# The product that makes the shifted q goes round the banks of the maxima instead of the score banks, and VectorE copies it out instead of ScalarE

## The chip, the cores and the metric

One core of one Trainium2 chip runs the whole kernel. The metric is the device time of one execution in microseconds (us), the median of several runs. The inputs are float32 throughout.

## What is computed

One transformer block on 2048 rows of 128 values: a modulated layer norm, attention with 16 heads of 8 dimensions with rotary embedding, a residual sum, a second norm and a mixture of 8 experts. Only attention bears on the change.

```
q = (x @ Wq.T + bq).reshape(B, N, H, d).transpose(0, 2, 1, 3)     # H = 16 heads, d = 8, N = 2048
q, k = _rope(q, k)
scores = jnp.einsum('bhnd,bhmd->bhnm', q, k) / jnp.sqrt(d)
attn = jax.nn.softmax(scores, axis=-1)
out = jnp.einsum('bhnm,bhmd->bhnd', attn, v)
...
logits = x @ gate_w.T ; top 2 of 8 experts by softmax ; out += expert(x) of both
```

## The kernel before

Attention is cut into 32 units: `NCH` = 4 chunks of 512 queries by `NP` = 8 pairs of heads. `QP` holds q of a pair (one head in partitions 0 to 63, the other in 64 to 127), `KR` and `K0` the keys, `VV` the values.

The scores are computed twice. The first time, a **fill** (`fill(f)`, line 624) puts the scores of 128 queries with 512 keys, both heads, into two PSUM banks of `MB`, which has four banks and so two places for fills in turn. VectorE takes their maxima in one reduction (`top_of(f)`, line 1206). There are `FILLS` = 16 fills in a unit. `negmax(w)` (line 1213) makes the negated maxima of unit w, GpSimd splits them into four bf16 parts in `SHIFT` (`split(w)`, lines 1443 to 1451), and `shift_rows(w)` (lines 651 and 653) makes q with the negated maxima in extra rows: one product of q with the identity, 512 columns, and four of 128 columns that add the parts. This is "the product" in what follows. A copy by ScalarE, `shift_out(w)` (line 974), brings it from its bank to `QS`.

The second time, **scores** (`score(v, s, j)`, line 641) are products of the keys with `QS`, so they come out with the maximum already taken off. Each goes to one of the three banks of `EB`, and ScalarE takes its exponential into `PR` (line 1015). `weigh` (line 668) multiplies `PR` by `VV` into `XB`; ones in `VV` give the sums of the softmax.

A unit has `STEPS` = 8 steps of two key tiles, four scores each (j = 0 to 3; even j in the upper half of the array's rows, odd j in the lower half, so that a pair runs side by side). The engines' programs are written out by hand, and every engine works through its own in order. In step (v, s) TensorE does: an item, if there is one; score 3 of the step before; score 0; two fills of a later unit; one product into a bank that is about to be overwritten, if the item is no expert product (`keep_clock`, line 605); scores 1 and 2; then `weigh` of the step before. Items are the product for the next unit in step `SHIFT_STEP` = 7 and, for the chunk behind, small steps of the projection, the routing and the experts.

`Ring` gives the items and scores their places in the three `EB` banks in the order in which TensorE comes to them; who takes place n waits until place n - 3 was read (`ring_taken`). Fill f waits until the reduction of fill f - 2 is done (`max_taken`), and the reduction until the fill is there (`max_full`). VectorE's program is the 16 reductions of a unit in order, with `negmax` behind the last and a few small operations of the chunk behind in between. SyncE loads a new q with `next_q(v)` when all fills of unit v and its product have been made.

Of the kernel before, what the change touches and what calls it, by code (L numbers as in the profile page):

```python
# [13 lines left out]
P = 128  # L14
# [15 lines left out]
UNITS = NCH * NP  # L30
# [67 lines left out]
def item_at(v, s):  # L98

    c, r = behind(v)  # L100
    if s == SHIFT_STEP and v + 1 < UNITS:
        return "shift", v + 1
    if c < 0:
        return None
    for name, at in (("wo", WO_AT), ("xt", XT_AT), ("lg", LG_AT), ("mt", MT_AT)):
        if (r, s) == at:
            return name, c
    return ("y", TPC * c + Y_AT.index((r, s))) if (r, s) in Y_AT and c < NCH - 2 else None
# [6 lines left out]
class Ring:  # L115
# [4 lines left out]
    def __init__(self):  # L120
        self.bank, self.place, self.before = {}, {}, {}
        self.add(("shift", 0))
        for v in range(UNITS):
            for s in range(STEPS):
                if item_at(v, s):
                    self.add(item_at(v, s))
                if (v, s) != (0, 0):
                    self.add(("score", *step_before(v, s), 3))
                for j in range(3):
                    self.add(("score", v, s, j))  # L130
        self.add(("score", UNITS - 1, STEPS - 1, 3))
# [6 lines left out]

SHIFT_STEP = 7


def build(nc, x, weights, rope, fills, w_up, w_down, out):
# [8 lines left out]
    with ExitStack() as ctx:  # L151
# [164 lines left out]
        def _(sp):  # L316
# [95 lines left out]
            def next_q(v):  # L412

                sp.wait_ge(max_full, FILLS * (v + 1))
                sp.wait_ge(ring_full, ring.place["shift", v] + 1)
                load_q(v + NP)
# [63 lines left out]
        def _(pe):  # L480
# [126 lines left out]
            def fill(f):  # L607

                w, i = divmod(f, FILLS)
                n, t = divmod(i, TPC)  # L610
                p = w % NP
                if f == 1:
                    pe.wait_ge(v_done, 2)
                if w == 0 and t == 0:
                    pe.wait_ge(pick_out, 2 + n)
                if w > 0 and i == 0:
                    pe.wait_ge(q_loaded[p], Q_LOADS * (w // NP + (1 if p else 0)))
                    if w < NP:
                        pe.wait_ge(k_loaded[p], K_LOADS)
                if f >= 2:  # L620
                    pe.wait_ge(max_taken, f - 1)
                for a in range(2):
                    at = slice(HALF * a, HALF * a + K_MAXIMA)
                    mm = nc.tensor.matmul(MB[:, 2 * (f % 2) + a, :], QP[at, p, t * P:(t + 1) * P],  # L624
                                          keys(p)[at, n * CW:(n + 1) * CW], start=True, stop=True)
                mm.then_inc(max_full, 1)
# [6 lines left out]
            def score(v, s, j):  # L633

                e, a = divmod(j, 2)
                tile = 2 * s + e
                at = slice(HALF * a, HALF * a + K_SCORE)
                if s == 0 and j == 0:
                    pe.wait_ge(ring_taken, ring.place["shift", v] + 1)
                bank = bank_free(("score", v, s, j))  # L640
                nc.tensor.matmul(bank, keys(v % NP)[at, tile * P:(tile + 1) * P], QS[at, v % 2, :],  # L641
                                 start=True, stop=True).then_inc(ring_full, 1)

            def shift_rows(w):

                pe.wait_ge(shift_split, w + 1)
                if w == 0:
                    pe.wait_ge(ident_b, 2)
                    pe.wait_ge(q_biased, 2 * (PROJ - DVE_PROJ))
                bank = bank_free(("shift", w))  # L650
                nc.tensor.matmul(bank, IDR[:, :], QP[:, w % NP, :], start=True, stop=True)  # L651
                for t in range(TPC):
                    mm = nc.tensor.matmul(bank[:, t * P:(t + 1) * P], SHIFT[:, w % 2, t, :, :].rearrange("p a r -> p (a r)"),  # L653
                                          IDB[:, :], start=False, stop=True, skip_group_check=True)
                mm.then_inc(ring_full, 1)

# [55 lines left out]
            def last_experts(s):  # L712
# [3 lines left out]
                if s == 0:  # L716
                    pe.wait_ge(max_taken, FILLS * UNITS)
                if half == 0:
# [7 lines left out]
            def item(name, n):  # L726
                if name == "shift":
                    shift_rows(n)
                if name == "wo":
# [10 lines left out]
            def step(v, s):  # L740
# [4 lines left out]
                if (v, s) != (0, 0):  # L745
                    score(*step_before(v, s), 3)
                score(v, s, 0)
                if f < FILLS * UNITS:
                    fill(f)
                    fill(f + 1)  # L750
# [71 lines left out]
            def tail_project(g):  # L822
                if g == 0:
                    pe.wait_ge(z_norm, 1)
                    pe.wait_ge(max_taken, FILLS * UNITS)
                if g == 0:
# [53 lines left out]
        def _(act):  # L880
# [87 lines left out]

            def shift_out(w):

                bank = full(("shift", w))
                if w >= 2:
                    act.wait_ge(ring_full, ring.place["score", w - 2, STEPS - 1, 3] + 1)
                nc.scalar.copy(QS[:, w % 2, :], bank).then_inc(ring_taken, 1)  # L974

            act.wait_ge(pick_cleared, 1)
# [75 lines left out]
            def item(name, n):  # L1052
                if name == "shift":
                    shift_out(n)
                if name == "wo":
# [29 lines left out]

            shift_out(0)
            act.wait_ge(lo_done, NCH + 1)
# [30 lines left out]
        def _(dve):  # L1118
# [83 lines left out]
            def top_of(f):  # L1202
                w, i = divmod(f, FILLS)
                n, t = divmod(i, TPC)
                dve.wait_ge(max_full, f + 1)
                nc.vector.tensor_reduce(TOPS[:, w % 2, :, t, n], MB[:, 2 * (f % 2):2 * (f % 2) + 2, :],  # L1206
                                        AX.X, ALU.max).then_inc(max_taken, 1)

            def negmax(w):
                dve.wait_ge(max_taken, FILLS * (w + 1))  # L1210
                if w >= 2:
                    dve.wait_ge(shift_split, w - 1)
                nc.vector.tensor_reduce(NEGMAX[:, w % 2, :], TOPS[:, w % 2, :, :, :].rearrange("p a t n -> p (a t) n"), AX.X, ALU.max,  # L1213
                                        negate=True).then_inc(negmax_done, 1)

            def few_recips(c):
# [75 lines left out]
            for f in range(FILLS + 2 * LEAD):  # L1292
# [3 lines left out]
                if f == FILLS - 1:  # L1296
                    negmax(0)
            for v in range(UNITS - 1):
                c, r = behind(v)
                for i in range(FILLS):  # L1300
                    f = FILLS * (v + 1) + i + 2 * LEAD
                    if f < FILLS * UNITS:
                        top_of(f)
# [90 lines left out]
        def _(pool):  # L1394
# [37 lines left out]
            def split(w):  # L1432
# [4 lines left out]
                if w >= 2:  # L1437
                    pool.wait_ge(ring_full, ring.place["shift", w - 2] + 1)
                part = [SHIFT[:, slot, :, :, PROD + k].rearrange("p t a -> p a t") for k in range(SHIFT_PARTS)]
# [190 lines left out]
```

## Time and profile before

| | |
|---|---|
| median of 3 runs | 811.61 us (811.45 to 823.27) |
| the profiled execution | 809.3 us, of which 807.4 us are the span from first to last instruction |
| TensorE (PE) | busy 777.2 us, 96% of the span |
| VectorE (DVE) | busy 659.5 us, 82% |
| ScalarE (ACT) | busy 607.8 us, 75% |
| GpSimd (POOL) | busy 138.1 us, 17% |

Times in the profile are microseconds from the start of the span. PE is TensorE's products and PEld its loads of weights, which can run beside a product; a product's start and end overlap with those of its neighbours, so a busy PE is not a PE at its peak. A bracket in the timeline says how long the engine was idle before an instruction and whose work ended the wait. L641 is line 641 of the kernel before.

### The profile page before, as it was taken

What the parts mean: (1) busy time and instruction counts of PE and PEld (TensorE: products, weight loads), DVE (VectorE), ACT (ScalarE), POOL (GpSimd) and SP (SyncE); (2) the same over time, 40 slices, a digit from 0 to 9 for tenths busy, and PEclk for the clock granted to TensorE, in tenths of its full rate; (3) what the DMA queues carried; (4) which work ended last, traced back from release to release, by engine and by line L of the source; (5) the groups of instructions that cost most, each with busy time, mean ns of one, the idle gap of its engine ahead of it and who ended that gap; (6) DMA issues with size and microseconds to landing.
All of it is one profiled execution on the core that took longest, in us unless ns stands there. A gap on an engine that the chain in (4) does not pass through costs nothing.

```text
span 807.4 us, 12745 instructions
## 1 busy us (share of the span) xinstructions
PE 777.2 (96%) x4764; PEld 311.8 (39%) x4802; DVE 659.5 (82%) x772; ACT 607.8 (75%) x1202; POOL 138.1 (17%) x257
## 2 busy tenths in 40 slices
PE   7999999999999999999999999999999999999986
PEld 3553333333333333334433333334433333333443
DVE  7779889888888898897788889896788889798236
ACT  6538888888888787786688788786688878888752
POOL 5561112000001112013011112004011111104012
PEclk9999999999999999999999999999999999999997
DMA  9533400000002000020001000020001000010010
GB/s 346 225 102 107 133 21 20 21 21 20 20 20 57 14 17 19 20 73 20 20 25 54 21 20 21 20 73 21 12 23 50 28 14 14 14 45 35 12 61 13
DMA packets 16994, 37.78 MB, mean 47 GB/s; under 512 B 3486, under 2 KB 3870, under 8 KB 15774
## 3 DMA queue, kind: packets, MB, share of 16 engines
q1 hardware_dynamic: 16502, 35.85, 13.3%
q10 hardware_dynamic: 432, 1.13, 0.4%
q8 instruction: 38, 0.62, 0.3%
q14 instruction: 22, 0.18, 0.1%
HBM read 23.47 MB, written 13.62 MB: 46 GB/s over the span
## 4 chain that ended last, share of the span: by engine, by line
PE 83%; DVE 8%; ACT 6%; issue 1%; DMA 1%; POOL 0%; DVEq 0%; ACTq 0%; POOLq 0%
PE XB L668 29%; PE EB L641 28%; PE MB L624 15%; DVE TOPS L1206 5%; ACT PR L1015 3%; PE EB L708 2%; ACT QS L974 2%; PE EB L651 2%; PE EB L506 1%; PE MB L721 1%; PE EB L653 1%; PE XB L554 1%; ACT PR L912 1%; PE EB L605 1%; DMA XG<-x 1%
## 5 line engine op out<-in xcount | busy, mean ns | idle before, releaser
L1206 DVE TENSOR_REDUCE TOPS<-MB 128x2 f32<-128x1024 f32 x512 | 606.1, 1220 | 105.3 <-PE MB L624 104.0
L1015 ACT ACTIVATE PR<-EB 128x512 f32<-128x512 f32 x1024 | 535.1, 602 | 99.2 <-PE EB L641 96.3
L668 PE MATMUL XB<-PR,VV 128*16 128x512 f32 x2048 | 269.2, 597 | 0.7 <-ACT PR L1015 0.7
L641 PE MATMUL EB<-QS,KR 36*128 36x512 f32 x768 | 235.5, 477 | 7.8 <-ACT PR L1015 7.0
L641 PEld LDWEIGHTS EB<-QS,KR 36*128 36x128 f32 x768 | 100.3, 183 | 189.2 <-ACT PR L1015 179.7
L624 PE MATMUL MB<-KR,QP 33*128 33x512 f32 x768 | 141.5, 429 | 2.4 <-DVE TOPS L1206 1.8
L1443 POOL TENSOR_TENSOR SHIFT<-NEGMAX,ZERO 128x8 bf16<-128x8 f32 x32 | 7.4, 232 | 581.3 <-DVE NEGMAX L1213 581.3
L624 PEld LDWEIGHTS MB<-KR,QP 33*128 33x128 f32 x768 | 72.6, 185 | 49.7 <-DVE TOPS L1206 47.6
L641 PE MATMUL EB<-QS,K 36*128 36x512 f32 x256 | 79.0, 474 | 2.1 <-ACT PR L1015 2.1
L641 PEld LDWEIGHTS EB<-QS,K 36*128 36x128 f32 x256 | 34.8, 184 | 65.3 <-ACT PR L1015 63.8
L668 PEld LDWEIGHTS XB<-PR,VV 128*16 128x16 f32 x2048 | 33.4, 94 | 63.6 <-ACT PR L1015 42.2
L624 PE MATMUL MB<-K,QP 33*128 33x512 f32 x256 | 49.7, 440 | 0.9 <-ACT K L942 0.8
L974 ACT CAST QS<-EB 128x512 fp32r<-128x512 f32 x32 | 18.8, 587 | 26.1 <-PE EB L653 26.1
L624 PEld LDWEIGHTS MB<-K,QP 33*128 33x128 f32 x256 | 24.2, 185 | 22.9 <-DVE TOPS L1206 12.6
L1517 POOL TENSOR_TENSOR HM<-H2T,MBC 128x1024 f32<-128x1024 f32 x12 | 25.3, 2140 | 0.0
L1313 DVE RECIPROCAL HT<-HT 112x512 f32<-112x512 f32 x1 | 3.4, 3353 | 25.9 <-POOL HT L1554 25.9
L1021 ACT COPY AS<-XB 128x512 f32<-128x512 f32 x31 | 18.2, 586 | 3.2
L651 PE MATMUL EB<-QP,IDR 128*128 128x512 f32 x32 | 16.1, 502 | 1.9 <-POOL SHIFT L1451 1.9
L708 PEld LDWEIGHTS EB<-WE,HM 128*128 128x128 f32 x128 | 14.9, 191 | 6.8 <-issue 6.0
L651 PEld LDWEIGHTS EB<-QP,IDR 128*128 128x128 f32 x32 | 6.0, 186 | 28.7 <-POOL SHIFT L1451 28.7
L708 PE MATMUL EB<-WE,HM 128*128 128x128 f32 x128 | 16.4, 281 | 0.0
L1050 ACT COPY YOUT<-EB 128x128 f32<-128x128 f32 x8 | 2.1, 266 | 16.3 <-PE EB L708 16.3
(187 smaller groups left out, 376.7 us busy)
## 6 DMA issues: line engine op xcount, KB each, us to landing
attn_sums<-AS SPq DMA_DIRECT2D x31, 256.0 KB
QP<-q_parts SPq DMA_DIRECT2D x124, 32.0 KB
KR<-k_parts SPq DMA_DIRECT2D x24, 128.0 KB
MBC<-masks SPq DMA_DIRECT2D x3, 1024.0 KB, 4.8
EARLY<-rope SPq DMA_DIRECT2D x4, 512.0 KB, 9.1
EARLY<-w_up SPq DMA_DIRECT2D x1, 2048.0 KB, 13.8
EARLY<-w_down SPq DMA_DIRECT2D x1, 2048.0 KB, 18.3
k_parts<-PART SPq DMA_DIRECT2D x4, 512.0 KB, 3.3
```

The source lines that it names most:

```text
L506: mm = nc.tensor.matmul(proj_banks(i)[n], W[:, at[n]:at[n] + P], HT[:, c, :], start=True, stop=True)
L554: mm = nc.tensor.matmul(expert_fold_bank(half)[:, at:at + P], UP[:, e, c, :], DOWN[:, e, c, :], start=(c == 0), stop=(c == INTER // P - 1))
L624: mm = nc.tensor.matmul(MB[:, 2 * (f % 2) + a, :], QP[at, p, t * P:(t + 1) * P], keys(p)[at, n * CW:(n + 1) * CW], start=True, stop=True)
L641: nc.tensor.matmul(bank, keys(v % NP)[at, tile * P:(tile + 1) * P], QS[at, v % 2, :], start=True, stop=True).then_inc(ring_full, 1)
L651: nc.tensor.matmul(bank, IDR[:, :], QP[:, w % NP, :], start=True, stop=True)
L668: mm = nc.tensor.matmul(XB[32 * j:32 * j + VW, :], VV[:, q, 2 * s + e, col:col + VW], PR[:, s % 2, j, :], start=(s == 0), stop=(s == STEPS ...
L708: mm = nc.tensor.matmul(bank[:, 0:P], HM[:, n % TPC, e, :], WE[:, e, :], start=(e == 0), stop=(e == NE - 1))
L974: nc.scalar.copy(QS[:, w % 2, :], bank).then_inc(ring_taken, 1)
L1015: nc.scalar.activation(PR[:, s % 2, j, :], bank, ACT.Exp, scale=SCALE).then_inc(ring_taken, 1)
L1021: nc.scalar.copy(AS[:, v % 2, :], XB[:, :]).then_inc(sums_out, 1)
L1206: nc.vector.tensor_reduce(TOPS[:, w % 2, :, t, n], MB[:, 2 * (f % 2):2 * (f % 2) + 2, :], AX.X, ALU.max).then_inc(max_taken, 1)
L1517: nc.gpsimd.tensor_tensor(HM[:, t, :, :], h, MBC[:, t, :, :], ALU.mult).then_inc(hm_done, 1)
```

## The change

The product leaves the ring of the `EB` banks. It takes a place in the turn of the two pairs of `MB` banks instead, between two fills (the first of its two banks is used), and VectorE copies it to `QS` in the turn of its reductions. Places of fills and products are counted together: `fill_place(f)` is f plus the products that stand before it, `shift_place(w)` the place of product w, ahead of fill 2 * (7 + 2) = 18 of each unit's count. All waits on `max_full` and `max_taken` go by these places. In step 7 the product now stands behind scores 3 and 0 and ahead of the two fills, and since it is no item any more, the `keep_clock` product of that step goes. The wait of the first product for `q_biased` moves to the first score.

```diff
 def item_at(v, s):
     c, r = behind(v)
-    if s == SHIFT_STEP and v + 1 < UNITS:
-        return "shift", v + 1
...
+def fill_place(f):
+    return f + max(0, (f - 2 * (SHIFT_STEP + LEAD)) // FILLS + 1)
+
+def shift_place(w):
+    return min(FILLS * w + 2 * (SHIFT_STEP + LEAD), FILLS * UNITS) + w
...
             def next_q(v):
-                sp.wait_ge(max_full, FILLS * (v + 1))
-                sp.wait_ge(ring_full, ring.place["shift", v] + 1)
+                sp.wait_ge(max_full, shift_place(v) + 1)
                 load_q(v + NP)
...
-                if f >= 2:
-                    pe.wait_ge(max_taken, f - 1)
+                m = fill_place(f)
+                if m >= 2:
+                    pe.wait_ge(max_taken, m - 1)
                 for a in range(2):
                     at = slice(HALF * a, HALF * a + K_MAXIMA)
-                    mm = nc.tensor.matmul(MB[:, 2 * (f % 2) + a, :], QP[at, p, t * P:(t + 1) * P],
+                    mm = nc.tensor.matmul(MB[:, 2 * (m % 2) + a, :], QP[at, p, t * P:(t + 1) * P],
...
             def score(v, s, j):
                 if s == 0 and j == 0:
-                    pe.wait_ge(ring_taken, ring.place["shift", v] + 1)
+                    pe.wait_ge(max_taken, shift_place(v) + 1)
...
             def shift_rows(w):
-                bank = bank_free(("shift", w))
+                m = shift_place(w)
+                pe.wait_ge(max_taken, m - 1)
+                bank = MB[:, 2 * (m % 2), :]
...
-                mm.then_inc(ring_full, 1)
+                mm.then_inc(max_full, 1)
...
             def step(v, s):
                 score(v, s, 0)
+                if s == SHIFT_STEP and v + 1 < UNITS:
+                    shift_rows(v + 1)
                 if f < FILLS * UNITS:
                     fill(f)
                     fill(f + 1)
...
         def _(act):
-            def shift_out(w):
-                bank = full(("shift", w))
-                if w >= 2:
-                    act.wait_ge(ring_full, ring.place["score", w - 2, STEPS - 1, 3] + 1)
-                nc.scalar.copy(QS[:, w % 2, :], bank).then_inc(ring_taken, 1)
...
         def _(dve):
+            def shift_out(w):
+                m = shift_place(w)
+                dve.wait_ge(max_full, m + 1)
+                if w >= 2:
+                    dve.wait_ge(ring_full, ring.place["score", w - 2, STEPS - 1, 3] + 1)
+                nc.vector.tensor_copy(QS[:, w % 2, :], MB[:, 2 * (m % 2), :]).then_inc(max_taken, 1)
...
                 for i in range(FILLS):
                     f = FILLS * (v + 1) + i + 2 * LEAD
+                    if i == 2 * SHIFT_STEP:
+                        shift_out(v + 1)
                     if f < FILLS * UNITS:
                         top_of(f)
```

TensorE's program in step 7 of a unit in the middle of the kernel, before, with the semaphores that each instruction waits for. L651 and L653 are the product, L641 the scores, L624 the fills (two rows each, one for each head), L605 the `keep_clock` product and L668 `weigh`.

```order
835 L651 MATMUL EB<-QP,IDR 128x512 [waits ring_taken,shift_split]
836 L653 MATMUL EB<-IDB,SHIFT 128x128 x4
837 L641 MATMUL EB<-QS,KR 128x512 [waits ring_taken] x2
838 L624 MATMUL MB<-KR,QP 128x512 [waits max_taken]
839 L624 MATMUL MB<-KR,QP 128x512
840 L624 MATMUL MB<-KR,QP 128x512 [waits max_taken]
841 L624 MATMUL MB<-KR,QP 128x512
842 L605 MATMUL EB<-W,IDB 128x512 [waits ring_taken]
843 L641 MATMUL EB<-QS,KR 128x512 [waits ring_taken] x2
844 L668 MATMUL XB<-PR,VV 16x512 [waits ring_taken]
845 L668 MATMUL XB<-PR,VV 16x512 x3
```

The same step of the same unit with the change, where the line numbers are those of the changed kernel: L653 are the scores, L664 and L666 the product, L634 the fills and L681 `weigh`.

```order
832 L653 MATMUL EB<-QS,KR 128x512 [waits ring_taken] x2
833 L664 MATMUL MB<-QP,IDR 128x512 [waits max_taken,shift_split]
834 L666 MATMUL MB<-IDB,SHIFT 128x128 x4
835 L634 MATMUL MB<-KR,QP 128x512 [waits max_taken]
836 L634 MATMUL MB<-KR,QP 128x512
837 L634 MATMUL MB<-KR,QP 128x512 [waits max_taken]
838 L634 MATMUL MB<-KR,QP 128x512
839 L653 MATMUL EB<-QS,KR 128x512 [waits ring_taken] x2
840 L681 MATMUL XB<-PR,VV 16x512 [waits ring_taken]
841 L681 MATMUL XB<-PR,VV 16x512 x3
```

The product moved from ahead of scores 3 and 0 to between them and the fills and writes `MB`, and the `keep_clock` product is gone.

VectorE's program over two units of the first chunk with the change: L1210 are the reductions, L1217 `negmax`, L1225 the copy of the product.

```order
77 L1210 TENSOR_REDUCE TOPS<-MB 128x2 [waits max_full] x14
78 L1217 TENSOR_REDUCE NEGMAX<-TOPS 128x8 [waits shift_split,max_taken]
79 L1210 TENSOR_REDUCE TOPS<-MB 128x2 [waits max_full] x2
80 L1225 CAST QS<-MB 128x512 [waits ring_full,max_full]
81 L1210 TENSOR_REDUCE TOPS<-MB 128x2 [waits max_full] x14
82 L1217 TENSOR_REDUCE NEGMAX<-TOPS 128x8 [waits shift_split,max_taken]
83 L1210 TENSOR_REDUCE TOPS<-MB 128x2 [waits max_full] x2
84 L1225 CAST QS<-MB 128x512 [waits ring_full,max_full]
```

Before, 16 reductions stood there from one `negmax` to the next; now the copy stands behind the second of them, ahead of the reductions of the two fills that follow the product on TensorE.

## Rows read from the trace of the kernel before

**Rows 1.** The page: granted TensorE clock, in tenths, in 40 slices of the span.

```profile
PEclk9999999999999999999999999999999999999997
```

**Rows 2.** Groups by line and shape: count | busy us, mean ns | idle before.

```profile
L1206 DVE TENSOR_REDUCE TOPS<-MB 128x2 f32<-128x1024 f32 x512 | 606.1, 1220 | 105.3 <-PE MB L624 104.0
L974 ACT CAST QS<-EB 128x512 fp32r<-128x512 f32 x32 | 18.8, 587 | 26.1 <-PE EB L653 26.1
L1213 DVE TENSOR_REDUCE NEGMAX<-TOPS 128x8 f32<-128x32 f32 x32 | 6.0, 186 | 1.1
L1162 DVE SCALAR_TENSOR_TENSOR PR<-EB,W,EARLY 128x512 f32<-128x512 f32 x6 | 4.2, 745 | 3.3 <-PE EB L506 3.3
L1182 DVE TENSOR_SCALAR CREP<-H2T 128x128 f32<-128x128 f32 x2 | 0.4, 218 | 0.0
L1146 DVE COPY MODC<-XB 128x2 f32<-128x2 f32 x1 | 0.2, 152 | 0.0
```

**Rows 3.** Timeline, an ordinary step: start us, length us, engine, line [idle before].

```profile
244.19 0.19 PEld L641 LDWEIGHTS EB<-QS,K 36*128 36x128 f32 x2 [0.85 <-ACT PR L1015]
...
244.72 2.07 ACT L1015 ACTIVATE PR<-EB 128x512 f32<-128x512 f32 x4 [0.53 <-PE EB L641]
...
244.96 2.36 DVE L1206 TENSOR_REDUCE TOPS<-MB 128x2 f32<-128x1024 f32 x2 [0.22 <-PE MB L624]
...
245.37 0.18 PEld L641 LDWEIGHTS EB<-QS,K 36*128 36x128 f32 x1 [0.28 <-ACT PR L1015]
245.80 0.13 PEld L668 LDWEIGHTS XB<-PR,VV 128*16 128x16 f32 x8 [0.25 <-ACT PR L1015]
...
246.78 0.19 PEld L641 LDWEIGHTS EB<-QS,K 36*128 36x128 f32 x2 [0.85 <-ACT PR L1015]
...
247.37 0.19 PEld L624 LDWEIGHTS MB<-KR,QP 33*128 33x128 f32 x2 [0.29 <-DVE TOPS L1206]
```

**Rows 4.** Timeline of step 7 of the same unit, the one with the product.

```profile
248.80 0.23 POOL L1451 TENSOR_TENSOR SHIFT<-REST,ZERO 128x8 bf16<-128x8 f32 x1
...
249.37 0.19 PEld L651 LDWEIGHTS EB<-QP,IDR 128*128 128x128 f32 x1 [0.85 <-POOL SHIFT L1451]
...
249.72 0.40 PE L653 MATMUL EB<-IDB,SHIFT 128*128 128x128 bf16 x4
250.04 0.19 PEld L641 LDWEIGHTS EB<-QS,K 36*128 36x128 f32 x2
...
250.15 0.59 ACT L974 CAST QS<-EB 128x512 fp32r<-128x512 f32 x1 [0.77 <-PE EB L653]
...
250.63 2.26 ACT L1015 ACTIVATE PR<-EB 128x512 f32<-128x512 f32 x4
250.82 2.36 DVE L1206 TENSOR_REDUCE TOPS<-MB 128x2 f32<-128x1024 f32 x2 [0.90 <-PE MB L624]
250.93 0.10 PEld L605 LDWEIGHTS EB<-W,IDB 128*128 128x128 bf16 x1 [0.36 <-ACT QS L974]
251.26 0.20 PEld L641 LDWEIGHTS EB<-QS,K 36*128 36x128 f32 x2 [0.24 <-ACT PR L1015]
...
251.72 0.13 PEld L668 LDWEIGHTS XB<-PR,VV 128*16 128x16 f32 x8 [0.25 <-ACT PR L1015]
...
252.70 0.18 PEld L641 LDWEIGHTS EB<-QS,K 36*128 36x128 f32 x2 [0.85 <-ACT PR L1015]
```

**Rows 5.** Busy us of each engine in three stretches, then PEclk, DMA share, GB/s.

```profile
48.00:58.00 10.00, 8.08 (x50) 5.30 (x49) 7.21 (x7) 3.44 (x6) 8.18 (x11) 1.00 0.32 94
783.50:787.20 3.70, 1.73 (x11) 1.16 (x10) 3.43 (x3) 0.14 (x1) 1.26 (x1) 1.00 0.21 75
787.30:794.00 6.70, 5.64 (x18) 3.38 (x20) 4.41 (x18) 0.67 (x2) 1.44 (x2) 0.50 0.00 0
```

**Rows 6.** Timeline of TensorE in the third of these stretches.

```profile
790.43 1.91 PE L605 MATMUL EB<-W,IDB 128*128 128x512 bf16 x4 [0.23 <-issue]
...
792.71 0.63 PE L605 MATMUL EB<-W,IDB 128*128 128x512 bf16 x1
```

More of the change, by code:

```diff
@@ L121, in __init__ @@
         self.bank, self.place, self.before = {}, {}, {}
-        self.add(("shift", 0))
         for v in range(UNITS):
@@ L139 @@
 SHIFT_STEP = 7
+def fill_place(f):
+    return f + max(0, (f - 2 * (SHIFT_STEP + LEAD)) // FILLS + 1)
+def shift_place(w):
+    return min(FILLS * w + 2 * (SHIFT_STEP + LEAD), FILLS * UNITS) + w
+PLACES = (FILLS + 1) * UNITS
 def build(nc, x, weights, rope, fills, w_up, w_down, out):
@@ L638, in score @@
                 if s == 0 and j == 0:
-                    pe.wait_ge(ring_taken, ring.place["shift", v] + 1)
+                    pe.wait_ge(max_taken, shift_place(v) + 1)
+                    if v == 0:
+                        pe.wait_ge(q_biased, 2 * (PROJ - DVE_PROJ))
                 bank = bank_free(("score", v, s, j))
@@ L648, in shift_rows @@
                     pe.wait_ge(ident_b, 2)
-                    pe.wait_ge(q_biased, 2 * (PROJ - DVE_PROJ))
-                bank = bank_free(("shift", w))
+                m = shift_place(w)
+                pe.wait_ge(max_taken, m - 1)
+                bank = MB[:, 2 * (m % 2), :]
                 nc.tensor.matmul(bank, IDR[:, :], QP[:, w % NP, :], start=True, stop=True)
@@ L716, in last_experts @@
                 if s == 0:
-                    pe.wait_ge(max_taken, FILLS * UNITS)
+                    pe.wait_ge(max_taken, PLACES)
                 if half == 0:
@@ L726, in item @@
             def item(name, n):
-                if name == "shift":
-                    shift_rows(n)
                 if name == "wo":
@@ L824, in tail_project @@
                     pe.wait_ge(z_norm, 1)
-                    pe.wait_ge(max_taken, FILLS * UNITS)
+                    pe.wait_ge(max_taken, PLACES)
                 if g == 0:
@@ L1052, in item @@
             def item(name, n):
-                if name == "shift":
-                    shift_out(n)
                 if name == "wo":
@@ L1084, in step @@
                     route_exp(c)
-            shift_out(0)
             act.wait_ge(lo_done, NCH + 1)
@@ L1204, in top_of @@
                 n, t = divmod(i, TPC)
-                dve.wait_ge(max_full, f + 1)
-                nc.vector.tensor_reduce(TOPS[:, w % 2, :, t, n], MB[:, 2 * (f % 2):2 * (f % 2) + 2, :],
+                m = fill_place(f)
+                dve.wait_ge(max_full, m + 1)
+                nc.vector.tensor_reduce(TOPS[:, w % 2, :, t, n], MB[:, 2 * (m % 2):2 * (m % 2) + 2, :],
                                         AX.X, ALU.max).then_inc(max_taken, 1)
             def negmax(w):
-                dve.wait_ge(max_taken, FILLS * (w + 1))
+                dve.wait_ge(max_taken, fill_place(FILLS * w + FILLS - 1) + 1)
                 if w >= 2:
@@ L1214, in negmax @@
                                         negate=True).then_inc(negmax_done, 1)
+            def shift_out(w):
+                m = shift_place(w)
+                dve.wait_ge(max_full, m + 1)
+                if w >= 2:
+                    dve.wait_ge(ring_full, ring.place["score", w - 2, STEPS - 1, 3] + 1)
+                nc.vector.tensor_copy(QS[:, w % 2, :], MB[:, 2 * (m % 2), :]).then_inc(max_taken, 1)
             def few_recips(c):
@@ L1297, in _ @@
                     negmax(0)
+                if f == 2 * (SHIFT_STEP + LEAD) - 1:
+                    shift_out(0)
             for v in range(UNITS - 1):
@@ L1437, in split @@
                 if w >= 2:
-                    pool.wait_ge(ring_full, ring.place["shift", w - 2] + 1)
+                    pool.wait_ge(max_full, shift_place(w - 2) + 1)
                 part = [SHIFT[:, slot, :, :, PROD + k].rearrange("p t a -> p a t") for k in range(SHIFT_PARTS)]
```

## The prediction

> **What bounds the kernel now.** The page's first part suggests TensorE, busy for 96% of the span, and the granted clock is full nearly to the end [rows 1]. But a busy TensorE is not one at its peak, so I went on to the timeline of one ordinary step and of one step 7, and followed in each what every wait ends on.
>
> The ordinary step lasts 246.78 - 244.19 = 2.59 us [rows 3]. Two waits lie in it. The weights of a step's second fill load when VectorE has finished the reduction of two fills earlier (247.37, 0.59 into the next step). Score 2 is loaded at 245.37, when ScalarE has read the bank of score 3. The second is what counts: scores 3 and 0 are loaded at 244.19, ScalarE starts at 244.72, its first exponential is over some 0.60 later, score 2 loads at 245.37, `weigh` at 245.80 (0.43 later) and the next step at 246.78 (0.98 later). This is a circle TensorE, ScalarE, TensorE: 0.53 + 0.65 + 0.43 + 0.98 = 2.59. TensorE has slack in it before score 2. VectorE idles for 0.22 a step.
>
> Step 7 lasts 252.70 - 249.37 = 3.33 us [rows 4], so the product costs 0.74 in each of 31 units. Its chain: the product first, from 249.37 until scores 3 and 0 are loaded at 250.04 (0.67); then these scores, whose exponential starts behind the copy of `QS` at 250.63 (0.59 after the load, 0.06 more than in an ordinary step); scores 1 and 2 at 251.26; `weigh` at 251.72 (0.46); the next step at 252.70 (0.98). All of the product stands ahead of the circle, and the copy adds next to nothing.
>
> **The change, part by part.**
>
> *ScalarE's copy goes.* 32 copies of 0.587 us are 18.8 us of ScalarE [rows 2], but only the 0.06 a unit above lie on the chain. *The `keep_clock` product goes.* It loads at 250.93, and the scores behind it wait until 251.26 for the exponential of score 3 anyway [rows 4]. Its cover is that wait, so its removal is worth nothing; the clock is a rival below.
>
> *The product stands behind scores 3 and 0.* ScalarE can start score 3 at 0.53 after the step's start as in an ordinary step, and score 2 may load at 1.18. By that circle the step would be free of the product. But TensorE is in order, and behind the product come two fills. The first needs the reduction of the fill ahead of the product, which is long done: the reductions that began at 244.96 ended at 247.32, and the same pair a step later ends about 0.55 into step 7. The second fill takes the place after next, and so waits for VectorE's copy. That wait is new. Behind it in TensorE's queue stand scores 1 and 2, `weigh` and the next step, and for score 1 waits ScalarE.
>
> The new chain of step 7, in us from the load of scores 3 and 0:
>
> - Until the product's weights load: 0.43. The product uses all rows of the array and the scores half each; where the shape changes like that behind a pair of scores, the next load comes 0.43 later (245.37 to 245.80) [rows 3].
> - The product: from 249.37 to the end of its last piece, 249.72 + 0.40 = 250.12: 0.75 [rows 4].
> - To the copy's start: 0.04, from 250.12 to ScalarE's start at 250.15 and a little for VectorE [rows 4]. VectorE is free by then.
> - The copy: 0.68. No row shows VectorE copying 512 columns from PSUM. Two elements from PSUM take 0.152; the reductions of 1024 and 32 elements, 1.220 and 0.186, make 1.042 ns for each further element; 0.152 + 510 x 0.001042 = 0.683 [rows 2]. Bounds by the nearest rows: ScalarE's copy of the same tile, 0.587, and VectorE's operation on 512 columns of PSUM with a second input, 0.745 [rows 2]. I take 0.68, between them, as it is built from VectorE's own rates.
> - To the load of the second fill: 0.05 (reductions end at 244.96 + 2.36 = 247.32, the fill loads at 247.37) [rows 3].
> - From that load to the load of `weigh`: 0.66. A lone pair needs 0.43 to the next shape. In rows 4 three pairs in a row (scores 3 and 0, two fills) need 250.93 - 250.04 = 0.89, so each further pair adds 0.23. Here there are two pairs, the fill and scores 1 and 2, whose banks are free by now.
> - `weigh` to the next step: 0.98.
>
> The sum is 0.43 + 0.75 + 0.04 + 0.68 + 0.05 + 0.66 + 0.98 = 3.59, against 3.33 now: 0.26 longer. With the copy at 0.587 it is 3.50, at 0.745 it is 3.65.
>
> The Trainium skill has a rule that speaks against this choice of engine: "Advanced Engine Details and Errata", section The Read-Write Bubble, says that ScalarE lies closer to PSUM and VectorE closer to SBUF, and that each should be used accordingly. Here the rows bear it out on ScalarE's side only, with its 0.587; by the cycle table of "VectorE: DVE Perf Modes", section on the TRN2 errata, the VectorE copy is an estimated (120 + 512) / 0.96 GHz = 0.66 us, which would make the sum 3.57.
>
> *VectorE afterwards.* The copy ends 1.90 into the step. Two reductions of 1.18 each end at 4.26, which is 4.26 - 3.59 = 0.67 into the next step; there the second fill loads at 0.72 instead of 0.59. It may load as late as 0.95 without harm (`weigh` loads at 1.61 there, less 0.66). So the delay ends there: VectorE's idle time, 0.90 in step 7 and 0.22 a step, absorbs 0.68.
>
> *The rest.* GpSimd finishes `SHIFT` at 249.03, ahead of the product's present start; the product now starts 0.43 later, so nothing waits there. `QS` is ready 1.90 into the step, and first used at 3.59 by score 0 of the next unit. SyncE's four loads of q start with the product's end, half a microsecond later, for a unit seven units on. At the start the copy stands in VectorE's idle time while GpSimd and TensorE finish the preparation: nothing. In unit 30 no fills stand behind the copy, so nothing waits; I count it as nothing.
>
> Sum: 30 steps x 0.26 = 7.8 us. Against the profiled execution, 809.3 + 7.8 = 817.1 us. The median shown is 2.3 us above that execution, so I forecast **819.4 us**, 1.0% above 811.61. A measurement of this kernel tells about 2% from no change, so this counts as the same.
>
> **The rivals.**
>
> *The wait on the copy is shorter than I make it: not slower.* It decides at a copy of 0.42, where the step is as long as now. VectorE's operation on 128 columns in SBUF takes 0.218, which is (0.218 - 0.152) / 126 = 0.5 ns an element, half of the reduction's price [rows 2]; at that rate the copy is 0.42, and the time 811.6. Against it: the reductions from PSUM run at 1.042 ns. Separately, the product's weights, 0.19, might load beside the scores as those of the fills do (250.04 to 250.15): step 3.40, 813.7 us. Against it: `weigh` behind scores never does. Both together: 3.14, 30 x -0.19, 805.9 us.
>
> *The second fill does not wait.* Then the step is 0.43 + 0.67 + 0.89 (three pairs in a row) + 0.98 = 2.97 and the time 811.6 - 30 x 0.36 = 801. The counted places exclude it; it has no chance of its own.
>
> *VectorE is later than I think: slower.* If a further 0.28 must be paid for it (a copy of 0.745 and 0.2 more in waits for two semaphores, or in the reductions after it), the time passes 827.8, the 2% line.
>
> *The clock falls: slower.* The step loses its `keep_clock` product and gains a stretch without work of up to 0.4 (the first fill loads at 0.43 + 0.67 = 1.10 and is through about 0.45 later, the second loads at 1.95). If TensorE ran at half its clock (1.2 in place of 2.4 GHz) in each step 7, a product of 512 columns would cost (1.91 - 0.63) / 3 = 0.43 in place of 0.23 [rows 6]. The chain holds nine such passes (one of scores, two of the product, one fill, one of scores, four in `weigh`'s 0.98), so 9 x 0.20 x 30 = 54 us: 873 us. For it: behind 783.50 to 787.20, where TensorE was busy 1.73 of 3.70 us, the clock is 0.50. Against it: from 48 to 58, with 8.08 busy of 10.00, it stayed at 1.00 [rows 5], and step 7 will be busier than that. "TensorE: Matmul & The Clock Gate", Part 1, of the Trainium skill holds that the clock falls when TensorE has been idle; the two stretches agree.
>
> **How the numbers follow.** Forecast as worked out, 815 to 823: 0.67. A shorter wait, 811 to 815: 0.14; 805 to 811: 0.06. VectorE later, 823 to 828: 0.06, and beyond: 0.02. The clock: 0.05. A range of 811 to 825 holds the first two cases and half of VectorE's lateness, 0.84. Faster by over 2%, below 795.4, has no case: 0.01. Slower by over 2%, above 827.8: 0.07. The same: 0.92.
>
> **What would show it.** Step 7 about 3.6 us from score load to score load; the load of the second fill ended by the copy of `QS` there, about 1.95 in; the copy at 0.68; the exponential of score 3 at 0.53; the next step at 2.59 with its second fill a little late; the clock at 1.00. I am wrong if the copy is near 0.4, if the second fill loads without a wait, if ordinary steps grow, or if the clock falls.

## The result and the profile after

| | before | after |
|---|---|---|
| median of 20 runs each | 811.84 us | 819.1 us |
| after to before, 95% interval | | 1.0088, 1.0067 to 1.0108 |
| the profiled execution | 809.3 us | 819.09 us |

The change costs 7.3 us, or 0.9%. The ratio leaves out executions at a lower clock: the longest of the kernel before took 824.00 us, but two of the changed kernel took 880.63 and 877.68 at a mean clock of 0.89 and 0.90, and since neither was the profiled one, it stays open whether the new wait brought that on.

From the page of the changed kernel: the granted clock in 40 slices of its span of 817.2 us, the chain that ended last by engine, and the group of the new copy.

```profile
PEclk8899999999999999999999999999999999999999
PE 85%; DVE 12%; issue 1%; ACT 1%; POOL 0%; DVEq 0%; ACTq 0%; POOLq 0%
L1225 DVE CAST QS<-MB 128x512 fp32r<-128x512 f32 x32 | 22.1, 691 | 23.4 <-PE MB L666 23.4
```

The copy takes 0.691 us. On the chain that ended last VectorE had 8% and ScalarE 6% before; now they have 12% and 1%. The clock is at nine tenths or more from the third slice on, and from the first `weigh` to the last it is 1.00. Who waited for the new copy is told by the view of its line (us in all, and how often):

```profile
  PEld MB L634: 20.0, 30
```

So a fill waited for it in exactly 30 units. The timeline of the changed kernel shows where; at a row's start are its start and its duration, and rows that nothing below uses are left out, here and in the timelines that follow. L653 are scores, L664 and L666 the product, L634 fills, L681 `weigh`, L1021 exponentials, L1210 reductions, L1225 the copy. The first row is the first `weigh` of all, the second the start of an ordinary step; step 7 begins at 254.27; the last three rows are the starts of unit 30's step 7 and of the step after it, and the last `weigh`.

```profile
65.54 0.13 PEld L681 LDWEIGHTS XB<-PR,VV 128*16 128x16 f32 x8 [0.24 <-ACT PR L1021]
...
251.68 0.19 PEld L653 LDWEIGHTS EB<-QS,K 36*128 36x128 f32 x2 [0.85 <-ACT PR L1021]
...
254.27 0.19 PEld L653 LDWEIGHTS EB<-QS,K 36*128 36x128 f32 x2 [0.85 <-ACT PR L1021]
254.70 0.19 PEld L664 LDWEIGHTS MB<-QP,IDR 128*128 128x128 f32 x1 [0.24 <-issue]
254.81 1.08 ACT L1021 ACTIVATE PR<-EB 128x512 f32<-128x512 f32 x2 [0.52 <-PE EB L653]
255.04 0.40 PE L666 MATMUL MB<-IDB,SHIFT 128*128 128x128 bf16 x4
255.48 0.69 DVE L1225 CAST QS<-MB 128x512 fp32r<-128x512 f32 x1 [0.67 <-PE MB L666]
256.09 2.35 DVE L1210 TENSOR_REDUCE TOPS<-MB 128x2 f32<-128x1024 f32 x2
256.22 0.18 PEld L634 LDWEIGHTS MB<-KR,QP 33*128 33x128 f32 x2 [0.67 <-DVE QS L1225]
256.23 0.50 PE L634 MATMUL MB<-KR,QP 33*128 33x512 f32 x2 [0.35 <-DVE QS L1225]
...
256.89 0.13 PEld L681 LDWEIGHTS XB<-PR,VV 128*16 128x16 f32 x8 [0.37 <-issue]
257.00 1.08 ACT L1021 ACTIVATE PR<-EB 128x512 f32<-128x512 f32 x2 [1.11 <-PE EB L653]
257.87 0.19 PEld L653 LDWEIGHTS EB<-QS,K 36*128 36x128 f32 x2 [0.85 <-ACT PR L1021]
258.49 0.19 PEld L634 LDWEIGHTS MB<-KR,QP 33*128 33x128 f32 x2 [0.32 <-DVE TOPS L1210]
...
764.11 0.19 PEld L653 LDWEIGHTS EB<-QS,KR 36*128 36x128 f32 x2 [0.85 <-ACT PR L1021]
...
767.08 0.18 PEld L653 LDWEIGHTS EB<-QS,KR 36*128 36x128 f32 x2 [0.85 <-ACT PR L1021]
...
791.68 0.13 PEld L681 LDWEIGHTS XB<-PR,VV 128*16 128x16 f32 x8 [1.00 <-ACT PR L1021]
```

The ordinary step is 254.27 - 251.68 = 2.59 us, as in [rows 3]. Step 7 is 257.87 - 254.27 = 3.60, against 3.33 in [rows 4]. Measured from one `weigh` to the next it is 3.59 to 3.61 in all 30 units, and 3.32 to 3.37 in the same units before. The product's weights load at once behind scores 3 and 0; ScalarE's exponential starts beside them; the copy starts 0.04 behind the product's last piece. The second fill then loads at 256.22, 1.95 into the step, on the copy; TensorE's products had stood still for 0.35 by then. Scores 1 and 2 stand behind it in TensorE's queue, and ScalarE waits 1.11 for them. In unit 30 no fills follow, and step 7 is 767.08 - 764.11 = 2.97. Before, it was 756.73 - 753.12 = 3.61 there:

```profile
753.12 0.50 PE L651 MATMUL EB<-QP,IDR 128*128 128x512 f32 x1
...
756.73 0.19 PEld L641 LDWEIGHTS EB<-QS,KR 36*128 36x128 f32 x2 [0.85 <-ACT PR L1015]
```

The account: from the first `weigh` to the last, 791.68 - 65.54 = 726.1 us, against 718.6 before (62.78 to 781.39). That is 7.5 more, and 30 x 0.27 - 0.64 = 7.5. The profiled execution is 9.8 longer, since its first `weigh` came 2.8 later and 0.5 less stands behind its last. From 30 to 38 us its granted clock was 0.62, and 1.00 in the kernel before. The variant *filler_in_wait* below, whose start is the same as the changed kernel's, also had 1.00 there and its first `weigh` at 62.7. So the 2.8 belong to that execution, not to the change.

### The profile page after: what moved, and what is told of

Same layout as the page of the kernel before. It is cut to its first block, busy times and chain, and to the rows that moved or that the text cites. A ratio compares the mean times of both kernels' runs of the same rounds, so it can differ in the third digit from the quotient of the medians.

```text
span 817.2 us, 12698 instructions
## 1 busy us (share of the span) xinstructions
PE 787.2 (96%) x4771; PEld 311.0 (38%) x4771; DVE 679.1 (83%) x804; ACT 592.0 (72%) x1170; POOL 137.3 (17%) x257
## 4 chain that ended last, share of the span: by engine, by line
PE 85%; DVE 12%; issue 1%; ACT 1%; POOL 0%; DVEq 0%; ACTq 0%; POOLq 0%
PE XB L681 28%; PE EB L653 28%; PE MB L634 17%; DVE TOPS L1210 6%; DVE QS L1225 3%; PE EB L721 2%; PE EB L515 2%; PE MB L664 2%; PE MB L734 1%; PE MB L666 1%; PE XB L563 1%; PE EB L614 1%; DVE XG L1374 1%; PE XB L530 0%; DVE WOUT L1339 0%
## 5 line engine op out<-in xcount | busy, mean ns | idle before, releaser
L1210 DVE TENSOR_REDUCE TOPS<-MB 128x2 f32<-128x1024 f32 x512 | 605.7, 1219 | 77.6 <-PE MB L634 76.2
L1021 ACT ACTIVATE PR<-EB 128x512 f32<-128x512 f32 x1024 | 534.9, 602 | 148.7 <-PE EB L653 148.5
L681 PE MATMUL XB<-PR,VV 128*16 128x512 f32 x2048 | 269.2, 597 | 0.7 <-ACT PR L1021 0.7
L653 PE MATMUL EB<-QS,KR 36*128 36x512 f32 x768 | 231.5, 471 | 0.4
L653 PEld LDWEIGHTS EB<-QS,KR 36*128 36x128 f32 x768 | 100.2, 184 | 199.9 <-ACT PR L1021 192.7
L634 PE MATMUL MB<-KR,QP 33*128 33x512 f32 x768 | 152.0, 444 | 11.0 <-DVE QS L1225 8.5
L634 PEld LDWEIGHTS MB<-KR,QP 33*128 33x128 f32 x768 | 72.4, 185 | 68.6 <-DVE TOPS L1210 49.1
L653 PE MATMUL EB<-QS,K 36*128 36x512 f32 x256 | 77.5, 467 | 0.0
L653 PEld LDWEIGHTS EB<-QS,K 36*128 36x128 f32 x256 | 34.7, 184 | 68.8 <-ACT PR L1021 68.1
L681 PEld LDWEIGHTS XB<-PR,VV 128*16 128x16 f32 x2048 | 33.4, 94 | 67.4 <-ACT PR L1021 38.3
L634 PE MATMUL MB<-K,QP 33*128 33x512 f32 x256 | 52.8, 456 | 3.0 <-DVE QS L1225 2.1
L1225 DVE CAST QS<-MB 128x512 fp32r<-128x512 f32 x32 | 22.1, 691 | 23.4 <-PE MB L666 23.4
L634 PEld LDWEIGHTS MB<-K,QP 33*128 33x128 f32 x256 | 24.4, 186 | 28.5 <-DVE TOPS L1210 14.6
L664 PE MATMUL MB<-QP,IDR 128*128 128x512 f32 x32 | 16.0, 500 | 1.9 <-POOL SHIFT L1466 1.9
L515 PE MATMUL EB<-HT,W 128*128 128x512 f32 x26 | 15.7, 703 | 0.0
```

The source lines that it names most:

```text
L515: mm = nc.tensor.matmul(proj_banks(i)[n], W[:, at[n]:at[n] + P], HT[:, c, :], start=True, stop=True)
L634: mm = nc.tensor.matmul(MB[:, 2 * (m % 2) + a, :], QP[at, p, t * P:(t + 1) * P], keys(p)[at, n * CW:(n + 1) * CW], start=True, stop=True)
L681: mm = nc.tensor.matmul(XB[32 * j:32 * j + VW, :], VV[:, q, 2 * s + e, col:col + VW], PR[:, s % 2, j, :], start=(s == 0), stop=(s == STEPS ...
L1021: nc.scalar.activation(PR[:, s % 2, j, :], bank, ACT.Exp, scale=SCALE).then_inc(ring_taken, 1)
L1225: nc.vector.tensor_copy(QS[:, w % 2, :], MB[:, 2 * (m % 2), :]).then_inc(max_taken, 1)
```

## The experiments

Each ratio is against the kernel before, run on the same chip. "Step 7" is measured from the load of scores 3 and 0 to the next such load (where the product came first, from the product). The column "by the steps" is the ratio that the changes of the steps would give: 30 units by the change of step 7 and of the step behind it, and unit 30, where step 7 loses 0.64 us with the product in `MB`, 0.45 in the last three kernels and 0.22 in *no_filler*.

| kernel | step 7, us | by the steps | ratio, 95% interval |
|---|---|---|---|
| before | 3.33 | | 1 |
| after | 3.60 | 1.0092 | 1.0088, 1.0067 to 1.0108 |
| no_filler | 3.33 | 0.9997 | 1.0006, 0.9977 to 1.0035 |
| filler_in_wait | 3.59 | 1.009 | 1.0108, 1.0070 to 1.0145 |
| scalar_copy | 3.58 | 1.0085 | 1.0070, 1.0047 to 1.0092 |
| scalar_one_wait | 3.49 | 1.005 | 1.0063, 1.0036 to 1.0091 |
| copy_twice | 4.33, 6.47 at half clock | | 1.3192, 1.3129 to 1.3256 |
| copy_twice_filled | 4.33 | 1.036 | 1.0354, 1.0298 to 1.0409 |
| order_alone | 3.08, next step 2.62 | 0.991 | 0.9921, 0.9890 to 0.9953 |
| order_vector | 3.07, next step 2.79 | 0.997 | 0.9970, 0.9941 to 0.9999 |
| between_fills | 3.09 | 0.991 | 0.9921, 0.9896 to 0.9946 |

**Is the keep_clock product worth anything?** *no_filler* is the kernel before without it in step 7.

```diff
-                if item_at(v, s) and item_at(v, s)[0] != "y":
+                if item_at(v, s) and item_at(v, s)[0] not in ("y", "shift"):
                     keep_clock(bank_free(("score", v, s, 1)), 1)
```

> The kernel before, without the keep_clock product of step 7 (31 products fewer), and nothing else. If the wait on the copy is what the change costs: step 7 stays at 3.33 us, since the scores behind that product wait for the exponential of score 3 anyway, and the time is that of before, 811.8 us within a few tenths of a per cent. If the missing product is the cause: step 7 at 3.6 us, or a lower granted clock, and 819 us.

From its timeline, the product of step 7, then the load of the next step's scores:

```profile
250.10 0.50 PE L651 MATMUL EB<-QP,IDR 128*128 128x512 f32 x1
...
253.43 0.19 PEld L641 LDWEIGHTS EB<-QS,K 36*128 36x128 f32 x2 [0.85 <-ACT PR L1015]
```

253.43 - 250.10 = 3.33, and the ratio is 1.0006. In a step with fills its removal costs and brings nothing. Unit 30 differs: without fills the step has two more `keep_clock` products, and in the kernel before TensorE came to all three only behind the copy. With two of them, step 7 of unit 30 is 757.15 - 753.76 = 3.39 in place of 3.61:

```profile
753.76 0.50 PE L651 MATMUL EB<-QP,IDR 128*128 128x512 f32 x1
...
757.15 0.18 PEld L641 LDWEIGHTS EB<-QS,KR 36*128 36x128 f32 x2 [0.85 <-ACT PR L1015]
```

So 0.22 of the 0.64 that the change gains there comes with this removal alone, and the rest with the product's move. *filler_in_wait* puts one such product into the new wait of the changed kernel:

```diff
                     fill(f)
+                    if s == SHIFT_STEP and v + 1 < UNITS:
+                        keep_clock(bank_free(("score", v, s, 1)), 1)
                     fill(f + 1)
```

> The changed kernel with a keep_clock product put back in step 7, between the two fills, so into the new wait. If TensorE really has nothing to do there from about 1.55 to 1.95 into the step: the filler loads at 1.53 and is through before 1.95, step 7 stays at 3.60 and the time at 819. If the wait is shorter than that: step 7 at 3.7 or more, 822 or more. If the missing filler cost clock: a higher granted clock and a shorter time than 819.

From its timeline: step 7's start, the added product's weights, the second fill, the next step.

```profile
251.42 0.19 PEld L653 LDWEIGHTS EB<-QS,K 36*128 36x128 f32 x2 [0.85 <-ACT PR L1023]
...
252.95 0.10 PEld L614 LDWEIGHTS EB<-W,IDB 128*128 128x128 bf16 x1 [0.25 <-issue]
253.37 0.19 PEld L634 LDWEIGHTS MB<-KR,QP 33*128 33x128 f32 x2 [0.33 <-DVE QS L1227]
...
255.01 0.19 PEld L653 LDWEIGHTS EB<-QS,K 36*128 36x128 f32 x2 [0.85 <-ACT PR L1023]
```

The fill loads 253.37 - 251.42 = 1.95 into the step, as without it, and step 7 is 3.59: TensorE really has nothing to do there.

**Is it the engine of the copy?** *scalar_copy* is the changed kernel with ScalarE copying from the `MB` bank, between the exponentials of scores 3 and 0. A semaphore of its own counts these copies, so the second fill waits for two counts, the copies and the reductions.

```diff
+            def place_free(m):
+                products = [w for w in range(UNITS) if shift_place(w) <= m - 2]
+                if m >= 2:
+                    pe.wait_ge(max_taken, m - 1 - len(products))
+                if products and shift_place(products[-1]) == m - 2:
+                    pe.wait_ge(shift_taken, len(products))
...
                     exp(*step_before(v, s), 3)
+                if s == SHIFT_STEP and v + 1 < UNITS:
+                    shift_out(v + 1)
```

> The changed kernel, but ScalarE copies the product out of its MB bank (between the exponentials of scores 3 and 0); place and order on TensorE stay. If the second fill's wait on the copy makes the loss: the copy is 0.587 us in place of 0.691, so step 7 is 3.60 - 0.10 = 3.50 us and the time about 819.1 - 30 x 0.10 = 816. If the loss is only that VectorE is the wrong engine for it: step 7 back at 3.33 and 812.

From its timeline (L661 scores, L995 the copy, L642 fills):

```profile
259.66 0.19 PEld L661 LDWEIGHTS EB<-QS,K 36*128 36x128 f32 x2 [0.85 <-ACT PR L1036]
...
260.87 0.59 ACT L995 CAST QS<-MB 128x512 fp32r<-128x512 f32 x1
...
261.56 0.21 PEld L642 LDWEIGHTS MB<-KR,QP 33*128 33x128 f32 x2 [0.62 <-issue]
...
263.24 0.19 PEld L661 LDWEIGHTS EB<-QS,K 36*128 36x128 f32 x2 [0.85 <-ACT PR L1036]
```

The copy is 0.10 shorter, but step 7 is 3.58: the copy ends at 261.46 and the fill loads 0.10 later, not 0.05 as behind a reduction [rows 3]; the rest of the step, 1.68 from that load, is 0.03 longer as well. To see whether the second count does this, *scalar_one_wait* leaves it out where the copy's own count already covers it:

```diff
-                if m >= 2:
-                    pe.wait_ge(max_taken, m - 1 - len(products))
                 if products and shift_place(products[-1]) == m - 2:
                     pe.wait_ge(shift_taken, len(products))
+                elif m >= 2:
+                    pe.wait_ge(max_taken, m - 1 - len(products))
```

> As scalar_copy, but the second fill waits for ScalarE's copy alone and not for the count of the reductions too, which is already reached. ScalarE's copy was 0.10 shorter than VectorE's, but step 7 only 0.02. If the second wait of that fill ate the difference: the load of the second fill 0.05 behind the copy's end in place of 0.10, step 7 at 3.50 to 3.53 us, 816 us. If not: 3.58 again.

```profile
252.85 0.19 PEld L661 LDWEIGHTS EB<-QS,K 36*128 36x128 f32 x2 [0.85 <-ACT PR L1036]
...
254.06 0.58 ACT L995 CAST QS<-MB 128x512 fp32r<-128x512 f32 x1
254.70 0.19 PEld L642 LDWEIGHTS MB<-KR,QP 33*128 33x128 f32 x2 [0.56 <-ACT QS L995]
...
256.34 0.19 PEld L661 LDWEIGHTS EB<-QS,K 36*128 36x128 f32 x2 [0.85 <-ACT PR L1036]
```

In this timeline the fill loads 0.06 behind the copy's end, and step 7 is 3.49. So the step shrinks by what the copy is shorter, and by no more. Even with the quicker engine it stays 0.16 above 3.33: the engine is the lesser part, the wait itself the greater. The medians of the two variants can't be told apart; their timelines can.

**Does the copy go into the step one to one?** *copy_twice* is the changed kernel with VectorE copying twice.

```diff
+                nc.vector.tensor_copy(QS[:, w % 2, :], MB[:, 2 * (m % 2), :]).then_inc(copied_once, 1)
+                dve.wait_ge(copied_once, w + 1)
                 nc.vector.tensor_copy(QS[:, w % 2, :], MB[:, 2 * (m % 2), :]).then_inc(max_taken, 1)
```

> The changed kernel, but VectorE copies the product twice, the second copy after the first is done; the place is free after the second. If step 7 is as long as the chain through the copy: 0.69 more for the second copy and about 0.05 between the two, so 3.60 + 0.74 = 4.34 us, nothing carried into the next step (its second fill again about 0.6 into it), and 819.1 + 30 x 0.74 = 841 us. If the wait on the copy were hidden in part: less than 0.5 a step, under 834.

Its median is 1073.14 us, its profiled execution took 1104.44. From its page, the granted clock; from its windows, two stretches (start and end, length, busy PE, PEld, DVE, ACT, POOL, clock, DMA share, GB/s); from its timeline, the first step 7 (L654 scores, L1226 and L1228 the copies, L635 fills, L682 `weigh`), an ordinary step later, and from a much later step 7 the second fill and `weigh` again:

```profile
PEclk8995555555555576555699555555599999555589
```

```profile
60.00:72.00 12.00, 11.87 (x80) 5.58 (x80) 10.66 (x13) 9.69 (x19) 1.31 (x1) 1.00 0.35 105
...
100.00:300.00 200.00, 195.29 (x766) 74.48 (x766) 117.31 (x110) 103.35 (x190) 13.74 (x33) 0.50 0.04 11
```

```profile
80.51 0.50 PE L635 MATMUL MB<-KR,QP 33*128 33x512 f32 x2 [1.07 <-DVE QS L1228]
...
81.17 1.91 PE L682 MATMUL XB<-PR,VV 128*16 128x512 f32 x8
...
152.50 0.29 PEld L654 LDWEIGHTS EB<-QS,KR 36*128 36x128 f32 x2 [1.69 <-ACT PR L1022]
...
156.53 0.29 PEld L654 LDWEIGHTS EB<-QS,KR 36*128 36x128 f32 x2 [1.69 <-ACT PR L1022]
...
894.21 0.50 PE L635 MATMUL MB<-KR,QP 33*128 33x512 f32 x2 [1.08 <-DVE QS L1228]
...
894.86 1.05 PE L682 MATMUL XB<-PR,VV 128*16 128x512 f32 x8
```

The clock was 1.00 before the first step 7. There TensorE stood still for 1.07 us on the copies, and the `weigh` soon behind it took 1.91; in the changed kernel it takes 1.05. Then the clock stayed at 0.50, the lower of its two levels (1.2 of 2.4 GHz), in ordinary steps too, at least from 100 to 300 us; these last 156.53 - 152.50 = 4.03 there. It did not go so each time: at 894.21 the same wait lies in a stretch at full clock, and the `weigh` behind it still takes 1.05. In ten of the 30 units step 7 ran at full clock with this wait in it (4.32 to 4.34), and behind seven of them the next step did so too. The mean clock of every execution of this kernel was between 0.656 and 0.717. So neither theory's time came about, and the question had to be put again, with the clock held. *copy_twice_filled* has three `keep_clock` products in the wait:

```diff
                     fill(f)
+                    if s == SHIFT_STEP and v + 1 < UNITS:
+                        keep_clock(bank_free(("score", v, s, 1)), 3)
                     fill(f + 1)
```

> copy_twice with three keep_clock products between the two fills of step 7, so in the wait that is now 1.1 us long. In copy_twice step 7 was 4.33 us where the clock was granted in full, as the chain says, but the clock fell to 0.50 for most of the execution. If it fell because TensorE had nothing to do in that wait: the fillers (0.3 to 0.4 for the first, 0.22 for each further) fit into it, the clock stays at 1.00, step 7 is 4.33 throughout and the time 819 + 30 x 0.73 = 841 us. If something else took the clock (VectorE's second copy, say): again 1050 to 1100 us.

```profile
PEclk8798999999999999999999999999999999999999
```

Above, the granted clock by its page; below, its timeline with the starts of step 7 and of the next step:

```profile
244.33 0.19 PEld L654 LDWEIGHTS EB<-QS,KR 36*128 36x128 f32 x2 [0.85 <-ACT PR L1024]
...
248.66 0.18 PEld L654 LDWEIGHTS EB<-QS,KR 36*128 36x128 f32 x1 [0.85 <-ACT PR L1024]
```

The clock is 1.00 from 72 to 820 us, and step 7 is 4.33: 0.73 more than 3.60, the second copy of 0.692 and the wait between the two. The copy lies on the path in full. And since three small products in the wait are all that separates 844.94 from 1073.14 us, it was the empty wait that let the clock fall in *copy_twice*. Why it did so behind some of these waits and not behind others, these runs do not show.

**Where would the moved product have been free?** The change moves the product and changes its banks and its engine. *order_alone* only moves it: behind scores 3 and 0, still in the ring of `EB` and copied by ScalarE, behind the exponential of score 0. The `keep_clock` product of step 7 goes here too, which *no_filler* showed to be worth nothing but in unit 30.

```diff
 def item_at(v, s):
-    if s == SHIFT_STEP and v + 1 < UNITS:
-        return "shift", v + 1
...
                 score(v, s, 0)
+                if s == SHIFT_STEP and v + 1 < UNITS:
+                    shift_rows(v + 1)
...
                     exp(v, s, j)
+                    if j == 0 and s == SHIFT_STEP and v + 1 < UNITS:
+                        shift_out(v + 1)
```

> The kernel before with one thing changed: in step 7 the product stands behind scores 3 and 0; it stays in the ring of the score banks, ScalarE copies it (behind the exponential of score 0), and no fill waits for it. The keep_clock product of step 7 is left out, since its bank would now make it wait for score 3's exponential with TensorE behind it. If the order is a gain and only the wait on the copy spoils it: score 2 now takes the bank of score 0, whose exponential ends about 0.53 + 0.49 + 0.60 = 1.62 into the step; it loads at 1.67, weigh at 2.10, the next step at 3.08, and the time is 811.8 - 31 x 0.25 = 804. If the order itself is the loss: step 7 at 3.4 or more and a time above 812.

From its timeline (lines nearly as in the kernel before):

```profile
247.79 0.19 PEld L641 LDWEIGHTS EB<-QS,K 36*128 36x128 f32 x2 [0.85 <-ACT PR L1015]
...
248.89 0.30 PEld L624 LDWEIGHTS MB<-KR,QP 33*128 33x128 f32 x4
...
250.87 0.19 PEld L641 LDWEIGHTS EB<-QS,K 36*128 36x128 f32 x2 [0.85 <-ACT PR L1015]
```

Both fills load in one row at 248.89, without a wait; step 7 is 3.08, and the kernel is 0.8% faster than before. The new order is a gain of 0.25 in step 7, of which the next step loses 0.03; the place among the fills, with VectorE's copy, turns it into a loss of 0.27. *order_vector* keeps this order and the `EB` ring, but VectorE copies, ahead of the step's reductions:

```diff
+            def shift_out(w):
+                dve.wait_ge(ring_full, ring.place["shift", w] + 1)
+                nc.vector.tensor_copy(QS[:, w % 2, :], EB[:, ring.bank["shift", w], :]).then_inc(shift_taken, 1)
...
+                    if i == 2 * SHIFT_STEP:
+                        shift_out(v + 1)
```

> As order_alone, but VectorE copies the product out of its score bank, ahead of the reductions of step 7's fills; no fill waits for the copy itself. Theory of the wait on the place alone: step 7 at 3.08 and 804 us as with ScalarE. Rival, VectorE's lateness counts as soon as the step is shorter: the copy ends at 1.9, the two reductions at 4.25, so the second fill of the next step loads about 1.2 into it in place of 0.59, 0.25 past what is harmless; that step grows from 2.59 to 2.8 to 2.9, and the time is 811 to 812.

From its timeline (L650 scores, L1217 the copy, L630 fills):

```profile
249.14 0.19 PEld L650 LDWEIGHTS EB<-QS,K 36*128 36x128 f32 x2 [0.85 <-ACT PR L1017]
...
252.21 0.19 PEld L650 LDWEIGHTS EB<-QS,K 36*128 36x128 f32 x2 [0.85 <-issue]
...
253.36 0.19 PEld L630 LDWEIGHTS MB<-KR,QP 33*128 33x128 f32 x2 [0.84 <-DVE TOPS L1205]
...
255.00 0.19 PEld L650 LDWEIGHTS EB<-QS,K 36*128 36x128 f32 x2 [0.85 <-ACT PR L1017]
```

Step 7 is short again, but now the second fill of the next step waits for VectorE until 1.15 into it, and that step is 2.79 instead of 2.59. Most of the gain is gone. So VectorE's lateness, which the longer step 7 of the changed kernel absorbs, is a price of its own where step 7 is short. Last, *between_fills* is order_alone with the product between the two fills, so that the first reduction can start sooner:

```diff
+                if f < FILLS * UNITS:
+                    fill(f)
                 if s == SHIFT_STEP and v + 1 < UNITS:
                     shift_rows(v + 1)
                 if f < FILLS * UNITS:
-                    fill(f)
                     fill(f + 1)
```

> As order_alone (score banks, ScalarE copies), but the product stands between the two fills of step 7 in place of ahead of both. Score 2 still waits for the exponential of score 0, so step 7 stays at 3.08 us; VectorE can start the first reduction at about 0.8 in place of 1.6, so the next step should be 2.59 in place of 2.62: 1 us less in all than order_alone, 804. If the second fill then comes late for VectorE or the scores: step 7 above 3.1.

```profile
250.27 0.19 PEld L641 LDWEIGHTS EB<-QS,K 36*128 36x128 f32 x2 [0.85 <-ACT PR L1016]
...
253.36 0.19 PEld L641 LDWEIGHTS EB<-QS,K 36*128 36x128 f32 x2 [0.85 <-ACT PR L1016]
```

By this timeline step 7 is 3.09, with 2.59 behind it where order_alone has 2.62. That difference of 0.02 to 0.03 a unit is too small for the medians: both ratios are 0.9921. Either beats both kernels of this case.

## Why the prediction was right, and where it was not

**The new wait** was named right: the product takes a place in a turn of two, so the second fill waits for the copy, in 30 units. Its chain came out at 3.60 for 3.59: the product's load 0.43 behind the scores, the copy's start 0.78 later (0.79 in the sum), the copy 0.691 for 0.68, the fill's load 0.05 behind it, `weigh` 0.67 after that for 0.66, the next step 0.98. The copy's price, built from VectorE's own rates, was 0.01 short. The cycle table of the Trainium skill's "VectorE: DVE Perf Modes", section on the TRN2 errata, had given an estimated 0.66, which is 0.03 short of the row.

**The copying engine.** The Trainium skill's "Advanced Engine Details and Errata", The Read-Write Bubble, prefers ScalarE for PSUM. The durations agree, 0.587 to 0.691, and scalar_one_wait shows that it would save about 0.1 of the step. It doesn't decide the sign.

**The keep_clock product** was worth nothing in 30 units, as counted, and 0.22 in unit 30, which was not: no_filler.

**Unit 30 was counted as nothing; that step failed.** The prediction looked only for what waits on the copy there, and found nobody. It forgot that in this unit too the product no longer stands ahead of scores 3 and 0, and that the `keep_clock` products set the pace there. Step 7 fell from 3.61 to 2.97, a gain of 0.64, 0.22 of it from the `keep_clock` product. It is a small term that had been left out of the sum.

**VectorE afterwards** was harmless as predicted, with a detail off: the next step's second fill loads at 258.49 - 257.87 = 0.62, not 0.72. The next reduction starts at 256.09, while the copy's row runs until 255.48 + 0.69 = 256.17; the sum had put one behind the other. That the delay can do harm, as soon as step 7 is shorter, was shown by order_vector.

**The total.** 30 x 0.26 = 7.8 was forecast; 30 x 0.27 - 0.64 = 7.5 is what the steps show, and the medians differ by 7.3. That the total is so close is in part luck: the step was made 0.01 too short in 30 units, and the gain of unit 30 went the other way.

**The rivals.** A shorter wait and an undelayed fill did not occur. The clock did not fall in the profiled execution, but copy_twice shows that this rival was closer and dearer than it was made: there a wait of 1.07 in place of 0.35 could bring it, and it was priced in step 7 alone (873 us), while in copy_twice it slowed the ordinary steps as well.

**Two expectations missed.** scalar_copy was expected at 3.50 and came at 3.58, for the count that the fill waits for in addition. copy_twice missed for the clock; where that was full, its step 7 was 4.33 for 4.34.

## What to carry to other kernels

A tile that moves into another engine's two-place turn makes the work after next wait for whoever empties it: before sharing a double buffer, follow the in-order queue to that instruction and price the wait as a full latency, product, copy and all. A move, its buffer and its engine are three changes, and the order alone may be worth what the other two spoil. Where a change lengthens a wait of TensorE, keep something in it until the granted clock has been seen.

## What had not been expected of the hardware

The clock: in *copy_twice* a stand of 1.07 us in one step was followed by half clock for more than 200 us, and TensorE's rows are 195.29 of 200.00 us busy between 100 and 300 us; behind seven later stands of 1.08 or 1.09 in the same place it stayed full. In the profiled executions 0.35 us in that place left it at 1.00, and so did the long wait with three products of 512 columns in it. What decides was not tried.

A second count on one TensorE instruction: with it the fill loaded 0.10 us behind the copy's end and the step was 3.58, without it 0.06 and 3.49.
